# Clearing the semaphores of each stage from SyncE alone instead of from all five engines, in an eight-stage kernel

**Profiler page.** One profiled execution on the slowest core, in us unless ns is written; L12 is line 12 of the kernel. 1 busy time (PEld: TensorE's weight loads), 2 busy tenths in 40 slices (PEclk: granted clock), 3 DMA queues, 4 the chain that ended last, 5 costly groups with the idle time before them and its releaser, 6 DMA issues. The chain is left out here.

```text
span 5634.3 us, 58405 instructions
## 1 busy us (share of the span) xinstructions
PE 4304.2 (76%) x19930; PEld 2614.5 (46%) x19930; DVE 2842.5 (50%) x4976; ACT 1767.7 (31%) x3177; POOL 2055.9 (36%) x2030
## 2 busy tenths in 40 slices
PE   5687789659999927936888699477777777599994
PEld 2665377435666617932444355122232232355662
DVE  5521561224444474234566322588898988621224
ACT  3112412222323311224555322344444443211222
POOL 3523032222222214641222111476666777440113
PEclk9756775779999968967999899687887778799997
DMA  4721250120000056963444110221121211170113
GB/s 113 229 64 29 54 181 19 48 72 1 16 8 12 8 176 183 297 187 94 115 113 121 47 55 19 65 62 54 63 64 64 64 62 64 64 227 19 46 45 136
DMA packets 325322, 473.12 MB, mean 84 GB/s; under 512 B 70998, under 2 KB 220822, under 8 KB 320902
## 3 DMA queue, kind: packets, MB, share of 16 engines
q1 hardware_dynamic: 309334, 439.06, 25.4%
q0 software_dynamic: 15696, 30.33, 1.9%
HBM read 343.65 MB, written 125.63 MB: 83 GB/s over the span
## 5 line engine op out<-in xcount | busy, mean ns | idle before, releaser
L2950 PE MATMUL mamba_pS<-mamba_hC,ident 128*128 128x512 f32 x1024 | 676.0, 759 | 291.6 <-POOL mamba_hC L3046 290.5
L3046 POOL TENSOR_TENSOR mamba_hC<-mamba_h_t,mamba_cb 128x512 f32<-128x512 f32 x512 | 665.3, 1303 | 364.2 <-DVE mamba_h_t L2668 351.6
L2668 DVE TENSOR_TENSOR_SCAN mamba_h_t<-mamba_pD,mamba_dB 128x512 f32<-128x512 f32 x512 | 622.8, 1217 | 62.2 <-ACT mamba_pD L2824 58.7
L2950 PEld LDWEIGHTS mamba_pS<-mamba_hC,ident 128*128 128x128 f32 x1024 | 208.9, 229 | 645.9 <-POOL mamba_hC L3046 561.8
L2824 ACT ACTIVATE mamba_pD<-mamba_delta,mamba_a_neg 128x512 f32<-128x512 f32 x512 | 345.6, 688 | 406.1 <-DVE mamba_h_t L2668 405.9
L2660 DVE TENSOR_TENSOR mamba_dB<-mamba_e_t,mamba_pB 128x512 f32<-128x512 f32 x512 | 340.7, 665 | 13.7 <-PE mamba_pB L2941 10.9
L2044 DVE TENSOR_REDUCE mha_nmax<-mha_pM 128x1 f32<-128x384 f32 (+3 forms) x352 | 217.0, 637 | 221.5 <-PE mha_pM L2326 219.0
L1677 POOL TENSOR_SCALAR mqa_prob<-mqa_prob,mqa_rinv 128x128 f32<-128x128 f32 (+3 forms) x256 | 136.9, 535 | 486.9 <-DVE mqa_rinv L1474 486.2
L1468 DVE TENSOR_REDUCE mqa_nmax<-mqa_pS 128x1 f32<-128x128 f32 (+3 forms) x256 | 124.6, 487 | 317.2 <-PE mqa_pS L1615 314.5
L1535 ACT ACTIVATE mqa_prob<-mqa_pS,mqa_nmax 128x128 f32<-128x128 f32 (+3 forms) x256 | 134.4, 525 | 465.9 <-DVE mqa_nmax L1468 465.9
L2163 ACT ACTIVATE mha_prob<-mha_pW 128x512 f32<-128x512 f32 (+1 forms) x352 | 190.8, 561 | 232.2 <-PE mha_pW L2344 230.6
(11 more groups left out here) (557 smaller groups left out, 9377.5 us busy)
## 6 DMA issues: line engine op xcount, KB each, us to landing
mamba_cb<-mamba_c SPq DMA_DIRECT2D x256, 256.0 KB, 3.0
expert_w<-in_L_ffn_W SPq DMA_DIRECT2D x48, 1024.0 KB, 5.8
delta_shared<-delta_w SPq DMA_DIRECT2D x64, 576.0 KB, 4.6
mha_qkT<-mha_parts_d SPq DMA_DIRECT2D x96, 256.0 KB, 6.5
delta_w<-delta_wst SPq DMA_DIRECT2D x32, 576.0 KB, 2.8
expert_w<-in_L_ffn_W SPq DMA_DIRECT2D x48, 256.0 KB, 6.3
top_w<-in_L_ffn_w SPq DMA_DIRECT2D x24, 512.0 KB, 11.5
top_xg<-top_slots SPq DMA_DIRECT2D x71, 128.5 KB, 2.0
```

The costliest lines, as they stand in the source:

```text
L2668: nc.vector.tensor_tensor_scan(h_t[:, n % RB, :], pD[n % 2][:, :], dB[:, n % RB, :], 0.0, ALU.mult, ALU.add).then_inc(z["scan_ready"], 1)
L2950: nc.tensor.matmul(pS[i][:, :], c.ident[:, :], hC[:, n % RB, :], start=(s == 0), stop=(s == NS - 1))\
L3046: nc.gpsimd.tensor_tensor(hC[:, n % RB, :], h_t[:, n % RB, :], cb[:, r % RC, :], ALU.mult)\
```

**Timings so far.**

| | before |
|---|---|
| device time, median of 3 | 5636.03 us (5628.19 to 5636.23) |
| profiled execution's own time | 5636.03 us |
| its span | 5634.3 us |
| TensorE busy | 4304.2 us (76%) |
| VectorE busy | 2842.5 us (50%) |
| GpSimd busy | 2055.9 us (36%) |
| ScalarE busy | 1767.7 us (31%) |
| mean granted TensorE clock | 0.835 |

**Task.**

```python
x = L0_attn_hidden_states
x = x + _layernorm(_L0_attn_ref(_layernorm(x), ...))   # delta rule with short and long filters
x = x + _layernorm(_L0_ffn_ref(_layernorm(x), ...))    # three matmuls and tanh
x = x + _layernorm(_L1_attn_ref(_layernorm(x), ...))   # multi-query attention
x = x + _layernorm(_L1_ffn_ref(_layernorm(x), ...))    # expert choice, 48 experts
x = x + _layernorm(_L2_attn_ref(_layernorm(x), ...))   # attention, 16 heads
x = x + _layernorm(_L2_ffn_ref(_layernorm(x), ...))    # SwiGLU on integer weights
x = x + _layernorm(_L3_attn_ref(_layernorm(x), ...))   # mamba
x = x + _layernorm(_L3_ffn_ref(_layernorm(x), ...))    # top-2 of 8 experts
return x
```

**Change tried.** Each stage's semaphores were cleared in turn by SyncE, ScalarE, VectorE, TensorE and GpSimd, one clear instruction per semaphore, each engine taking every fifth. Now SyncE issues all of those instructions. The barrier behind them is the same.

```diff
@@ -54,9 +54,8 @@
     def clear(self):
 
 
-        engines = (self.nc.sync, self.nc.scalar, self.nc.vector, self.nc.tensor, self.nc.gpsimd)
-        for i, s in enumerate(self.sems):
-            engines[i % len(engines)].sem_clear(s)
+        for s in self.sems:
+            self.nc.sync.sem_clear(s)
         self.nc.all_engine_barrier(sem_only=True)
```

**Forecast.** The prediction took the slowest engine's row of clears to bound each stage boundary, with the next loads waiting behind it. 22.9 - 8.5 + 1.8 = 16.2 us more gave 5652 us, range 5641 to 5664 us.

**After the run.** The kernel now needs 0.55% more time.

| | before | all clears on SyncE |
|---|---|---|
| device time, median of 6 each | 5625.98 us (5617.1 to 5636.23) | 5660.52 us (5653.86 to 5667.45) |
| ratio, 95% interval | | 1.0055 (1.0039 to 1.0073), +22 to +41 us |
| span of the profiled execution | 5634.3 us | 5651.8 us (+17.5) |
| TensorE busy | 4304.2 us | 4293.4 us |
| mean granted TensorE clock, profiled execution | 0.835 | 0.835 |

The kernel became slower, by some 31 us.

What follows compares the result with a forecast made beforehand.

Steps and rivals of the forecast that it cites:

- The boundary is bound by the slowest row of clears, and the loads wait behind it: At stage ends: the slowest engine's clears end the stretch, nothing runs beside them, and SyncE's next loads follow the barrier.
- 58 ns per clear, 22.9 us for the 394 that moved, less 8.5 us of waiting, plus 1.8 us of handshake, 16.2 us in all: Nine boundaries: moved clears lengthen SyncE's row, its wait for TensorE goes, 0.2 us handshake each stays; net 16.2 us.
- The rival, in which the spacing of 58 ns came from five engines clearing at once and would fall to 30 ns: SyncE's row at boundaries: 394 clears need only 11.8 us, net 5 us, 5641 us, no measurable change; chance of same 0.25.
- The long row stalling on the fetch of its instructions: SyncE's row at boundaries: one sequencer may stall fetching its instructions, a cost above the sum; no size of its own given.
- The stages run as before, so all of the difference is the sum: Between boundaries: stages unchanged; all 16.2 us lie on the path, as next loads start later and engines have no other work.
- a longer pause costs TensorE no clock: TensorE at boundaries: it pauses there already, so 2 us more should cost it no clock that it still has.
- The forecast time, 5652 us: Whole kernel with all clears on SyncE: 5652 us, range 5641 to 5664 us; chance of slower 0.73.

**Why the prediction was right in its range, by luck, and short by half in its size.**

The main cause of the measured outcome is the row of clears itself. With all 498 clears on SyncE the nine stage boundaries (from SyncE's first clear to its release from the barrier) take 31.9 us where they took 14.7 us, and the loads of the next stage leave that much later; clearing every semaphore twice added another 26.8 us in the boundaries and about 25 us in the device time, and 15 clears over ranges in place of the 498 took 28.6 us off the boundaries and about 31 us off the time. That is 17.2 us of the 31 us (22 to 41) measured. The other 14 us (5 to 24), the surplus, are in no boundary. Some 2 to 3 us of them show in two stages, where TensorE's full clock returns later in one and the length grows in both; the cause of the rest is not settled.

- **The boundary is bound by the slowest row of clears, and the loads wait behind it: right.** SyncE reached the barrier at 27.7 us and waited for TensorE until 28.9 us before; with the change it arrives last, at 32.6 us, and the first load leaves at 32.89 us instead of 29.14 us.
- **58 ns per clear, 22.9 us for the 394 that moved, less 8.5 us of waiting, plus 1.8 us of handshake, 16.2 us in all: right, 17.2 us in the trace.** The row of 98 took 6.1 us in one boundary and 5.6 us in the next. The step from one clear to the next was 57 to 58 ns in both; the first row had a pause in it.
- **The rival, in which the spacing of 58 ns came from five engines clearing at once and would fall to 30 ns: wrong.** Alone, SyncE kept 57 to 58 ns, and with the four others clearing beside it 98 clears took the same 6.1 us. The spacing is SyncE's own. The Trainium skill, Perfetto Trace Analysis, section Sequencer-only Instruction (DRAIN, etc), says that the profiler's window of such an instruction holds its execution alone, and not the fetch and decode or the push of the update; the trace fits that, with a median of 30 ns reported out of 58 ns from start to start, though it does not divide the hidden part.
- **The long row stalling on the fetch of its instructions: pauses there are, but small.** In four of the nine rows SyncE paused once, for 0.37 to 0.47 us, which makes 1.4 of the 17.2 us; the kernel before had no such pause. With each clear doubled, the pauses in a row of 196 came 128 clears apart. That fits instructions fetched in blocks, but no trace names what SyncE waited for.
- **The stages run as before, so all of the difference is the sum: this is the step that failed.** It put the time between the boundaries at no change. Five runs in which SyncE alone clears at the boundary (the change twice, each clear doubled, 15 range clears, dummy clears of the others behind the barrier) were 13 to 19 us slower than their boundaries explain, 12 to 17 us by the medians. Four runs in which SyncE clears everything but others clear too were -7 to +7 us off. With 15 range clears the boundaries shrank by 11.4 us and the device time still rose by 6 us (1.0001 to 1.0019). The reason given, that a longer pause costs TensorE no clock, misses at least in part: in the SwiGLU stage full clock came back 16.6 us after the barrier instead of 15.5 us, and the last stage took 758.5 us at a granted clock of 0.89 instead of 756.5 us at 0.90. But both are so with the 15 range clears and their shorter pause too (17.1 us, 758.3 us), so it is not the length of the pause that does it.
- **What the rest of the surplus is stays open.** It does not grow with the pause (3.3 us of boundaries and 58.7 us show the same 17 us), it doesn't follow TensorE's clears or those of the other three as far as runs with intervals of 8 us to each side can tell, and restoring the lengths of the four streams behind the barrier left 13 us of it. The 2 to 3 us in the two stages are there in every kernel with another row on SyncE, also where the surplus is near nothing, so they do not make the difference between the two groups. A kernel that differs from the one before only in 98 harmless instructions at its start moved by -6 us (-13 to 0), and one and the same kernel gave +23 us (15 to 30) on one chip and +11 us (5 to 16) on another. Three of the four runs with a small surplus come from that second chip, and none with a large one is known to, so part may be placement and part the difference between chips. The traces give the rest to no stage: two executions of one kernel differed in the first stage alone by 1028.4 against 1038.2 us.
- **The mean clock goes with part of the surplus.** Over 114 executions the time fell by about 3.4 us for each 0.001 of mean granted clock within a kernel. The mean clock was 0.8348 in the repeat of the change against 0.8375 beside it, and 9 of the 19 us go with that; with the 15 range clears it was 0.8367, and only 3 of the 17 us do. Whether the clock is the cause or follows it no run shows.
- **The forecast time, 5652 us, against 5660.5 us, inside the range of 5641 to 5664 us: this was luck.** It was reckoned from 5636.03 us, the median of three, where six executions gave 5625.98 us. The high base made up for 10 us of what was missing from the sum. From 5625.98 us the same sum gives 5642 us and the same margins a range of 5631 to 5654 us, which the measured time lies outside.

**What to carry to other kernels.**

A serial tail behind a barrier costs the count of its instructions times the spacing of their starts on the engine that comes last, so read the spacing from first and last start and not from the reported duration, which was half of it (30 of 58 ns). Sharing the clears over five engines kept nine boundaries at 14.7 us against 31.9 us. When the traced boundary and the timed difference disagree, repeat the kernel and vary the suspected cost up and down before the rest is given a name: here the rest stayed when the cost was cut to a tenth. And ask of two profiled executions where each lies among the others of its kernel: these two agreed with the sum to 1.3 us, by chance, while the medians lay 34.5 us apart.

**What the runs showed of the hardware.**

- A clear of one semaphore was reported with 30 ns on SyncE, 41 on ScalarE, 44 on GpSimd, 54 on VectorE and 56 on TensorE; started one behind the other, SyncE's came every 55 to 58 ns and TensorE's every 117 ns.
- Some of SyncE's rows had pauses of 0.37 to 0.47 us, and where a row held two of them they stood 128 clears apart.
- One clear over a range of 98 semaphores took 195 ns, where 98 clears take 5.6 to 6.1 us. The nine boundaries then took 3.3 us.
- TensorE's full clock returned 15.4 to 15.5 us after the barrier ahead of the SwiGLU stage in two traces and 16.4 to 17.2 us after it in nine, though its first matmul of that stage came at 8.0 to 8.2 us in all of them.
- With the same boundaries, 32.1 us, one kernel was 23 us slower than the one before on one chip and 11 us slower on another. A difference of two tenths of a per cent between kernels of this length needs runs on more than one chip.
